# Records of the edges gathered in the first gather stage, keys asked for by ScalarE two rounds ahead

## The edit

The gathers of records leave the second attention passes, and `rs_d` with its stores and loads is gone. In the gather stage of m = 0 GpSimd gathers the eight tiles of records of a round straight into `hRB`, two rounds ahead, behind its own eight gathers of rows. The keys of a round are asked for by ScalarE instead of SyncE, two rounds ahead, as soon as VectorE has made the masks that read the buffer. VectorE makes the masks of a round first and then the indices of the next round's gather; before, it was the other way round.

```diff
@@ -89,7 +89,6 @@
     own_d = [dram("tot0_d", (R * P, U * (C + EA))), dram("tot1_d", (R * P, U * C))]
     tot_d = [own_d[0], own_d[1], own_d[1]]
     rec_d = dram("rec_d", (R * P, U * RW))
-    rs_d = dram("rs_d", (R * P, U * RW))
     skey_d = dram("skey_d", (SIDE * P + P,))
     rec_rows = rec_d.rearrange("q (u w) -> (q u) w", w=RW)
     eaT_d = dram("eaT_d", (NT, KA, TN), BF16)
@@ -173,6 +172,7 @@
         s_idx = sem("s_idx")
         s_pool = sem("s_pool")
         s_prep, s_setup, s_pe, s_dclr = [sem(n) for n in ["s_prep", "s_setup", "s_pe", "s_dclr"]]
+        s_rs = sem("s_rs")
         s_v = sem("s_v")
         s_gate = sem("s_gate")
 
@@ -342,9 +342,8 @@
 
         RT = sb("RT", [P, 2, U, RW])
         t_at = sems("t_at", 2)
-        RG = sb("RG", [P, 2, 4, RW])
-        rGI = sb("rGI", [P, 2, 4], I32)
-        r_g, r_st = sems("r_g", 2), sems("r_st", 2)
+        rGI = sb("rGI", [P, 2, U], I32)
+        r_st = sems("r_st", 2)
         r_c = sem("r_c")
 
 
@@ -627,11 +626,6 @@
                         sp.sem_inc(s_gate, 1)
                         sp.dma_start(rec_d[bass.ds((i - 1) * P, P), :].rearrange("p (u w) -> p u w", u=U),
                                      RT[:, 1 - s, :, :]).then_inc(r_st[1 - s], 16)
-                    if m and inside(i - 1):
-                        sp.wait_ge(r_g[1 - s], 64 * ((m - 1) * RS[1 - s] + h + (s - 1) // 2 + 1))
-                        sp.sem_inc(s_gate, 1)
-                        sp.dma_start(rs_d[bass.ds((i - 1) * P, P), 4 * (m - 1) * RW:4 * m * RW],
-                                     RG[:, 1 - s, :, :].rearrange("p u w -> p (u w)")).then_inc(r_st[1 - s], 16)
 
                 def p2_round(i, rr, h, m=m, record_parts=record_parts):
                     s, r = rr % 2, m * R + i
@@ -677,18 +671,6 @@
                 p_rounds(sp, p2_round)
 
 
-            def key_load(m, i, s):
-                if m or not isinstance(i, int) or i > 1:
-                    sp.wait_ge(h_m, m * R + i - 1)
-                    sp.sem_inc(s_gate, 1)
-                sp.dma_start(hKB[:, s, :, :].rearrange("p u e -> p (u e)"),
-                             skey_d[bass.ds(i * (U * P), U * P)].rearrange("(o n) -> o n", o=1)
-                             .to_broadcast([P, U * P])).then_inc(h_kb[s], 16)
-
-            def record_load(i, s):
-                sp.dma_start(hRB[:, s, :, :].rearrange("p u w -> p (u w)"), rs_d[bass.ds(i * P, P), :]
-                             ).then_inc(h_rb[s], 16)
-
             def g_load(i, b):
                 for t in range(4):
                     sp.dma_start(gX[b][:, t, :, :], tile_of(4 * i + t)(y_d)).then_inc(g_in[b], 16)
@@ -714,10 +696,6 @@
                 def h_round(i, s, n, m=m):
                     if not isinstance(i, int) or i > 0:
                         totals_out(m, i - 1, 1 - s)
-                    if not isinstance(i, int) or i < R - 1:
-                        key_load(m, i + 1, 1 - s)
-                        if m == 0:
-                            record_load(i + 1, 1 - s)
                     if m == 0 and isinstance(i, int) and i == 0:
                         for b in range(2):
                             g_load(b, b)
@@ -733,10 +711,7 @@
                         sp.wait_ge(e_st[k], 16 * (NA * m + 1))
                         sp.wait_ge(e_se[k], 16 * (NA + 1))
                 else:
-                    for s in range(2):
-                        sp.wait_ge(r_st[s], 16 * M * RS[s])
-                    record_load(0, 0)
-                key_load(m, 0, 0)
+                    sp.sem_inc(s_rs, 1)
                 b_rounds(sp, h_round)
                 totals_out(m, R - 1, 0)
                 if m == 0:
@@ -977,18 +952,7 @@
                     pool.tensor_copy(RT[:, s, :, COL_OWN], IDX[:, 1, bass.ds(i * U, U)]).then_inc(r_c, 1)
                     pool.tensor_copy(RT[:, s, :, COL_LAST], IDX[:, 3, bass.ds(i * U, U)]).then_inc(r_c, 1)
 
-                def records(i, s, h, m=m):
-                    pool.wait_ge(r_st[s], 16 * (m * RS[s] + h))
-                    pool.sem_inc(s_gate, 1)
-                    pool.tensor_copy(rGI[:, s, :], IDX[:, 2, bass.ds(i * U + 4 * (m - 1), 4)]).then_inc(r_c, 1)
-                    pool.wait_ge(r_c, (m + 1) * R + i + 1)
-                    pool.sem_inc(s_gate, 1)
-                    for k in range(4):
-                        pool.indirect_dma_start(RG[:, s, k, :], None, rec_rows,
-                                                bass.IndirectOffsetOnAxis(ap=rGI[:, s, k:k + 1], axis=0),
-                                                bounds_check=edge_last, oob_is_err=False).then_inc(r_g[s], 16)
-
-                def p2_round(i, rr, h, m=m, record_ends=record_ends, records=records):
+                def p2_round(i, rr, h, m=m, record_ends=record_ends):
                     s = rr % 2
                     if inside(i) and m == 0:
                         record_ends(i, s, h)
@@ -1002,8 +966,6 @@
                         pool.tensor_tensor(bNR[:, :], bRS[:, 1, :], bNG[:, :], ALU.mult).then_inc(p_nr, 1)
                     if inside(i - 1):
                         p2_scatter(i - 1, 1 - s)
-                    if inside(i) and m:
-                        records(i, s, h)
 
                 if m == 0:
                     pool.wait_ge(z_v, 1)
@@ -1018,6 +980,20 @@
                         pool.wait_ge(l_st[s], 16 * M * RS[s])
 
 
+            def records(i, s):
+                pool.tensor_copy(rGI[:, s, :], IDX[:, 2, bass.ds(i * U, U)]).then_inc(r_c, 1)
+                pool.wait_ge(r_c, 2 * R + i + 1)
+                if not isinstance(i, int) or i > 1:
+                    pool.wait_ge(h_m, i - 1)
+                pool.sem_inc(s_gate, 1)
+                for u in range(U):
+                    pool.indirect_dma_start(hRB[:, s, u, :], None, rec_rows,
+                                            bass.IndirectOffsetOnAxis(ap=rGI[:, s, u:u + 1], axis=0),
+                                            bounds_check=edge_last, oob_is_err=False).then_inc(h_rb[s], 16)
+
+            pool.wait_ge(s_rs, 1)
+            for k in range(2):
+                records(k, k)
             for m in range(M):
                 def h_gather(i, s, n, m=m):
                     r = m * R + i
@@ -1030,6 +1006,8 @@
                                                 bass.IndirectOffsetOnAxis(ap=hGI[:, s, u:u + 1], axis=0),
                                                 bounds_check=n_last if m else edge_last, oob_is_err=False
                                                 ).then_inc(h_g[s], 16)
+                    if m == 0 and (not isinstance(i, int) or i < R - 2):
+                        records(i + 2, s)
 
                 if m:
                     for k in range(2):
@@ -1174,11 +1152,29 @@
                 p_rounds(act, p2_round)
 
 
+            def key_load(i, s):
+                act.dma_start(hKB[:, s, :, :].rearrange("p u e -> p (u e)"),
+                              skey_d[bass.ds(i * (U * P), U * P)].rearrange("(o n) -> o n", o=1)
+                              .to_broadcast([P, U * P])).then_inc(h_kb[s], 16)
+
+            act.wait_ge(s_dclr, 1)
+            act.wait_ge(s_rs, 1)
             for m in range(M):
+                if m:
+                    for k in range(2):
+                        act.wait_ge(e_st[k], 16 * (NA * m + 1))
+                        act.wait_ge(e_se[k], 16 * (NA + 1))
+                for k in range(2):
+                    key_load(k, k)
+
                 def h_round(i, s, n, m=m):
                     r, groups = m * R + i, h_groups[m]
                     act.wait_ge(h_lp, r + 1)
                     act.copy(hLS[:, s, 0:AW[m]], ps[6 + s][0:U + 1, 0:AW[m]]).then_inc(h_ls, 1)
+                    if not isinstance(i, int) or i < R - 2:
+                        act.wait_ge(h_m, r + 1)
+                        act.sem_inc(s_gate, 1)
+                        key_load(i + 2, s)
                     if m == 0 and past(i - 1):
                         g_rows(i - 1, 0, 1 - s)
                     for b, group in enumerate(groups):
@@ -2211,7 +2207,7 @@
                     if m or past(i - 2):
                         v.wait_ge(h_g[s], 16 * U * (m * RS[s] + n))
                     if m == 0:
-                        v.wait_ge(h_rb[s], 16 * (n + 1))
+                        v.wait_ge(h_rb[s], 16 * U * (n + 1))
                         v.sem_inc(s_gate, 1)
                         v.tensor_copy(IDX[:, 6, cols], hRB[:, s, :, COL_OWN])
                         v.tensor_copy(hGI[:, s, :], hRB[:, s, :, COL_LAST]).then_inc(h_gi, 1)
@@ -2222,8 +2218,6 @@
                 def h_round(i, s, n, m=m, gather_index=gather_index, g_stats=g_stats, g_scale=g_scale,
                             step_base=step_base):
                     r, cols = m * R + i, bass.ds(i * U, U)
-                    if not isinstance(i, int) or i < R - 1:
-                        gather_index(i + 1, 1 - s, n + s)
                     v.wait_ge(h_kb[s], 16 * (m * RS[s] + n + 1))
                     if m or past(i - 2):
```

(2 more changed lines are left out.)

## The program it belongs to

```python
def gnn(x, edge_index, edge_attr, ...):
    h = relu(layernorm(x))
    for m in range(3):                                  # attention layers
        hw = h @ Ws[m]
        e = leaky(hw @ a_src[m] [src] + hw @ a_dst[m] [dst])   # with a loop on each node
        alpha = segment_softmax(e, dst)
        h = h + sigmoid(segment_sum(alpha * hw[src], dst) + bias[m])
    x = x + h
    g = relu(layernorm(x))
    for m in range(3):                                  # edge_index[0] = src is the target here
        ee = edge_attr @ enc_w[m] + enc_b[m]
        t = g[dst] + ee          if m == 0 else concat(g[dst], ee)
        agg = segment_sum(t, src)                       # the segments go by src
        g = relu(bn(agg @ w1[m] + b1[m])) @ w2[m] + b2[m]      # relu after all but the last
    return x + g
```

## Where the time went without the edit

| | before |
|---|---|
| median of 3 runs, us | 11475.79 (11463.98 to 11485.58) |
| profiled execution, us | 11466.84 |
| its span, us | 11465.2 |
| PE, DVE, ACT, POOL busy, us | 7428.5, 5067.7, 4222.4, 6391.0 |
| PE, DVE, ACT, POOL busy, share of the span | 65%, 44%, 37%, 56% |
| DMA packets in the hardware queue q1, in the software queue q0 | 1320244, 196784 |

### Its profile

How to read it: one execution, slowest core, us unless ns; L and a number is a source line. 1 busy time by engine, 2 the same in 40 slices (tenths; PEclk the granted TensorE clock), 3 DMA queues, 4 the chain that set the end, 5 groups by cost and what they waited for, 6 DMA issues and landing times.

```text
span 11465.2 us, 167530 instructions
## 1 busy us (share of the span) xinstructions
PE 7428.5 (65%) x38956; PEld 5343.6 (47%) x38956; DVE 5067.7 (44%) x21687; ACT 4222.4 (37%) x8737; POOL 6391.0 (56%) x6557
## 2 busy tenths in 40 slices
PE   5666666780055510444443343799999899998999
PEld 3333333770055510444422222566666577665667
DVE  5666666894555531444422222444322223222444
ACT  5666665440022200333322222466511455211444
POOL 5666665677666677566632222672166672466760
PEclk8777777995577755677755555899966899766999
DMA  4555554665533355333333433786533787434997
GB/s 148 176 174 178 174 174 163 182 190 198 194 110 111 113 171 198 110 119 119 115 125 123 129 122 126 231 268 204 156 116 116 225 278 222 138 120 152 319 309 245
DMA packets 1525690, 1960.66 MB, mean 171 GB/s; under 512 B 240186, under 2 KB 977768, under 8 KB 1519146
## 3 DMA queue, kind: packets, MB, share of 16 engines
q1 hardware_dynamic: 1320244, 1567.25, 41.7%
q0 software_dynamic: 196784, 388.68, 11.7%
q10 hardware_dynamic: 8390, 2.21, 0.1%
HBM read 1046.92 MB, written 943.93 MB: 174 GB/s over the span
## 4 chain that ended last, share of the span: by engine, by line
PE 37%; issue 9%; DMA 9%; POOL 9%; DVE 3%; SPq 3%; ACT 3%; DVEq 0%; POOLq 0%; ACTq 0%
PE ps L1541 8%; PE ps L1528 8%; PE ps L1480 4%; PE ps L1500 3%; POOL bXs L942 3%; PE ps L1499 3%; POOL aT L1029 2%; DMA hRB<-rs_d 2%; PE ps L1529 2%; DMA eET<-eaT_d 2%; ACT aYG L1205 2%; PE ps L1446 2%; PE ps L1518 2%; PE ps L1447 1%; POOL y_d L967 1%
## 5 line engine op out<-in xcount | busy, mean ns | idle before, releaser
L1029 POOL DMA_INDIRECT aT<-x_d,hGI x784 | 818.3, 1044 | 1243.3 <-DMA x_d<-aH 766.7
L1059 POOL DMA_INDIRECT agg_d<-aYG,fOI x1176 | 1204.0, 1024 | 461.1 <-issue 321.3
L1528 PE MATMUL ps<-aS,W1X 128*128 128x512 f32 x2352 | 1220.2, 600 | 47.0 <-DMA eET<-eaT_d 45.9
L1480 PE MATMUL ps<-aT,hLM 128*9 128x128 f32 (+1 forms) x2352 | 536.5, 419 | 1011.1 <-DVE aH L2242 442.4
L1229 ACT ACTIVATE aT<-ps,BNT,BNS 128x512 f32<-128x512 f32 x1176 | 905.9, 774 | 657.7 <-PE ps L1529 638.2
L1541 PE MATMUL ps<-W,aT 128*128 128x128 f32 x9408 | 1108.4, 276 | 36.8 <-ACT aS L1223 36.8
L1541 PEld LDWEIGHTS ps<-W,aT 128*128 128x128 f32 x9408 | 1073.5, 192 | 60.9 <-ACT aS L1223 59.2
L1288 PE MATMUL ps<-aT,W 128*128 128x512 f32 x1176 | 834.3, 816 | 391.2 <-DVE aT L1707 391.1
L1029 POOL DMA_INDIRECT aT<-gc_d,hGI x392 | 423.2, 1080 | 1033.6 <-DVE hGI L2217 924.8
L942 POOL DMA_INDIRECT bXs<-x_d,bGI x784 | 792.3, 1011 | 250.8 <-issue 227.0
L1480 PEld LDWEIGHTS ps<-aT,hLM 128*9 128x9 f32 x2352 | 298.7, 132 | 1222.2 <-DVE aH L2242 422.6
(11 more groups left out here) (356 smaller groups left out, 18313.3 us busy)
## 6 DMA issues: line engine op xcount, KB each, us to landing
x_d<-aO SPq DMA_DIRECT2D x392, 256.0 KB
x_d<-aH SPq DMA_DIRECT2D x392, 256.0 KB
msg_d<-bXs SPq DMA_DIRECT2D x147, 512.0 KB, 2.7
bXs<-msg_d SPq DMA_DIRECT2D x147, 512.0 KB
bXd<-skey_d SPq DMA_DIRECT2D x147, 512.0 KB, 5.3
aX<-y_d SPq DMA_DIRECT2D x292, 256.0 KB, 3.3
agg_d<-zeros SPq DMA_DIRECT2D x197, 290.0 KB
agg_d<-zeros SPq DMA_DIRECT2D x197, 256.0 KB, 3.6
```

What stands on the lines that cost most here:

```text
L1029: pool.indirect_dma_start(hX[:, s, u, 0:C], None, gin_in[m], bass.IndirectOffsetOnAxis(ap=hGI[:, s, u:u + 1], axis=0), bounds_check=n_last ...
L1059: pool.indirect_dma_start(agg_d[m], bass.IndirectOffsetOnAxis(ap=fOI[:, s, u:u + 1], axis=0), fS[:, s, u * AW[m]:(u + 1) * AW[m]], None, b ...
L1480: mm = pe.matmul(last, hLM[:, s, u, :], hX[:, s, u, 0:w], start=(u == 0), stop=(u == U - 1 and first_round))
L1528: pe.matmul(z, W1X[:, m, h * P:(h + 1) * P], eHT[:, k, :], start=True, stop=False)
```

## Measured

The kernel now needs 8.9% less time.

The changed kernel takes 10449.23 us (median; 10435.31 to 10469.46) beside 11472.25 us for the kernel before on the same chip: ratio 0.9109, 95% interval 0.9091 to 0.9126. It is faster by 1023 us.

A forecast was written before the change was run, and what follows sets the result against it. It took late loads behind record gathers to bound the second passes, and late records the first gather stage, where GpSimd's transfers would become the limit: 11475 - 370 - 210 - 310 = 10585 us, range 10470 to 10720 us.

The forecast's parts named there:

- Faster, by the two second passes and the first gather stage, with the gather stages of m = 1 and 2 unmoved.: Whole kernel: 370 us saved in second pass m = 1, 210 in m = 2, 310 in first gather stage; faster 0.95.
- What differs is that SyncE waits for the record gathers before it starts the next loads, and TensorE waits for those.: Second passes: the record gather delays SyncE's next loads, for which TensorE waits 327 us in m = 2.
- the other half of the step: Second pass of m = 1: without the record gather, GpSimd's scatters themselves are the limit, as in m = 0.
- m = 1 runs like m = 0, 520 us.: Second pass of m = 1: without the record gather it falls from 890 to about 520 us, 370 saved.
- In m = 2 a serial chain stays, so 4.3 of the 6.2 us a round are saved.: Second pass of m = 2: chain of statistics, GpSimd's power, ScalarE and next sums limits the saving to 210 us.
- The gather stage of m = 0 becomes 49 rounds of 23 us with 16 transfers each, and 20 us of start.: First gather stage: GpSimd's eight row and eight record transfers set the round; 1147 us for 1457, 310 saved.
- That the record gathers do not overlap the chain of that stage: First gather stage, slower case: round grows by 12 us, 588 in all, second passes stay load-bound; about 12060 us, chance 0.03.

## Afterwards

### Why the prediction named the right places and missed the size

The main cause of the measured 1023 us: the 392 record gathers, over 11 us of GpSimd for each eight tiles, left two passes in which GpSimd's time counted, and went into a stage where GpSimd was idle 1034 of 1457 us. Put back into the two passes, with nobody waiting for them, they cost 519 us. In the first gather stage the records are now there in time: GpSimd's wait for VectorE's index fell from 925 us to nothing, and the stage from 1457 to 1092 us. With the keys and the order of masks and index left as they were before, the kernel took 10439.11 us, as fast as with the whole change. With the keys and the order changed alone, it was 249 us faster than before, and that stage took 1215 us: the keys and the order shorten it too, but bring nothing more once the records are there in time.

- *Faster, by the two second passes and the first gather stage, with the gather stages of m = 1 and 2 unmoved.* These are the right places: they gave 333, 344 and 365 us, and the other two moved by 4 and -18 us. The predicted 10585 us lay 136 us above the measured 10449 us, which is below the range of 10470 to 10720 us.
- *What differs is that SyncE waits for the record gathers before it starts the next loads, and TensorE waits for those.* This step named the lesser part. With the gathers back on GpSimd and no wait of SyncE behind them, TensorE waited 28 us for loads in m = 1 instead of 342, and the pass still took 820 us, for 895 before and 562 without the gathers: the limit was GpSimd, 12 transfers a round, and TensorE's wait mostly what that limit looks like from TensorE. That the saving for m = 1 came out near all the same is owed to the other half of the step, that without the gathers GpSimd's scatters are the limit.
- *m = 1 runs like m = 0, 520 us.* Mis-sized by 37 us the other way: 333 saved for 370 expected. The pass of m = 0 itself takes 535 us, which one window of 38 scatters in 50 us had made 515. In m = 1 after the change it is 562 us: behind its first scatter GpSimd waits 57 us for VectorE there (46.7 + 9.5 + 1.2), in m = 0 of the same kernel about 10 us, while m = 0 has 24 us of copies on GpSimd that m = 1 has not.
- *In m = 2 a serial chain stays, so 4.3 of the 6.2 us a round are saved.* This is the term that failed: 7.0 us a round were saved, 344 us for 210. A chain does set the round, through statistics, GpSimd's power and ScalarE as named, though on through VectorE's new rows and not through TensorE's sums. But it is 15.0 us long and not the 17.3 us that the subtraction left (an old round of 21.6 us, less 4.3): the 4.3 us rested on no row, and the chain had not been added up piece by piece. The saving is above the 6.2 us that a gather of four tiles holds GpSimd because SyncE's wait and the late loads went as well: with the gathers back and unawaited, this pass took 982 us, for 1071 before and 727 without them.
- *The gather stage of m = 0 becomes 49 rounds of 23 us with 16 transfers each, and 20 us of start.* Right in the limit: GpSimd, idle for want of an index 925 us before, waits under 2 us for others now. Mis-sized by 55 us: a round is 22.3 us (1091.5 / 49), and the start is no addition, since the two rounds of records fetched at the start are missing at the end. The prediction's own figures give 11.6 us for eight record gathers (twice the 6.24 us of four, less one wait of 0.87), which it rounded to 12; measured are 11.5. That the index waits for late records was not the whole reason for the old round either: with the keys and the order changed alone, and the records still stored by SyncE and loaded one round ahead, the stage fell to 1215 us.
- *That the record gathers do not overlap the chain of that stage* (about 12060 us) did not come about: VectorE waits 132 us for records in the whole stage, and none of it reaches GpSimd.

Of the error of 136 us, the terms give 134 us for m = 2 and 55 us for the gather stage, less 37 us for m = 1; the rest is spread over the other stages. It was chance that the error in m = 1 had the other sign and hid a part of the other two.

### What to carry to other kernels

An engine that waits for a load names the last link, not the price: count what the engine ahead of that load has to do in a round and how long that engine itself waits for others, and see whether the round gets shorter when nobody waits for it. Work moved to a stage in which its engine is idle is free only while the stage's new limit stays below its old time; here GpSimd's 16 transfers, 22.3 us, stood against an old round of 29.7 us. Where a chain is said to stay, add up its pieces from one round of the timeline instead of taking a part off the old round.

### What the runs showed of the hardware

An indirect transfer held GpSimd about as long for 128 records of 80 bytes as for 128 rows of 512 bytes: 1069 and 1007 ns in the changed kernel, 1002 and 1072 ns with the records alone moved, each with 0.3 us to the next. Between these two sizes, smaller records do not make a gather cheaper for GpSimd. The Trainium skill, in "Perfetto Trace Analysis", section "DMA Instruction — SWDGE (GPSIMD)", says that the recorded end of such an instruction is the moment when the last descriptor is written and not when the data has moved; the trace agrees, as the kernel with the keys and the order changed alone shows. Its timeline has the last gather of a round so (start us, us, what, idle ahead of it):

```profile
6406.28 1.00 POOL L1022 DMA_INDIRECT aT<-gc_d,hGI  x1 [0.31 <-issue]
```

and its chain of waits has, from the start of this gather to the landing of its rows:

```profile
6406.28 2.51 DMA aT<-gc_d,hGI
```

The recorded end is at 6407.28 us, and the rows, for which TensorE waits, are there at 6408.79 us, 1.5 us later. "GPSIMD Engine Reference", section "4. When to use GPSIMD", of the Trainium skill says that a pair of GpSimd's cores writes these descriptors; that fits a time that does not go by bytes, though no run here varied the number of rows.

TensorE's granted clock rose in the passes that became shorter, from a mean of 0.77 to 0.91 in m = 1 and from 0.72 to 0.83 in m = 2 (means over stretches at its two levels, 1.2 and 2.4 GHz); with the gathers put back and unawaited it was 0.78 and 0.74. Its busy time for the same matmuls in m = 1 fell from 507.6 to 450.3 us with the change. Whether that gave any of the time was not tried; the chain of a round of m = 2 after the change holds no piece of TensorE.
